# Value products of two groups of four heads accumulated in one PSUM bank

**Trace summary.** One profiled execution on the slowest core, in us unless ns is written; L12 is line 12 of the kernel. 1 busy time (PEld: TensorE's weight loads), 2 busy tenths in 40 slices (PEclk: granted clock), 3 DMA queues, 4 the chain that ended last, 5 costly groups with the idle time before them and its releaser, 6 DMA issues.

```text
span 2558.5 us, 102575 instructions
## 1 busy us (share of the span) xinstructions
PE 2237.2 (87%) x44398; PEld 1405.0 (55%) x44398; DVE 1764.9 (69%) x5525; ACT 1442.5 (56%) x2646; POOL 1042.2 (41%) x1261
## 2 busy tenths in 40 slices
PE   2689999999999999999998888887888777888983
PEld 1345565656555656565555445786644444437872
DVE  6777888787878888888888774224677767852212
ACT  0257777777777777777755555342244434554441
POOL 6233434343434343434455554333244554452135
PEclk9789999999999999999988889999998888889997
DMA  4244433333433433433222203575522221206774
GB/s 117 82 137 118 128 117 123 114 124 113 127 117 116 130 107 119 125 121 110 78 68 69 83 25 107 166 227 161 150 62 66 62 68 60 61 18 194 218 211 111
DMA packets 162531, 288.76 MB, mean 113 GB/s; under 512 B 28504, under 2 KB 116312, under 8 KB 160344
## 3 DMA queue, kind: packets, MB, share of 16 engines
q1 hardware_dynamic: 153696, 264.23, 33.9%
q0 software_dynamic: 8384, 17.97, 2.6%
HBM read 227.33 MB, written 95.96 MB: 126 GB/s over the span
## 4 chain that ended last, share of the span: by engine, by line
PE 67%; DVE 14%; ACT 6%; issue 4%; POOL 3%; DMA 2%; another core or an unknown queue 2%; SPq 2%; POOLq 0%; ACTq 0%; DVEq 0%
PE bank L484 25%; PE bank L650 11%; PE bank L604 10%; PE bank L794 5%; DVE mx L1287 4%; PE bank L804 4%; PE bank L668 3%; PE bank L491 2%; ACT L915 1%; PE bank L612 1%; ACT big L885 1%; DVE xs L1186 1%; ACT fhT L915 1%; ACT OT L891 1%
## 5 line engine op out<-in xcount | busy, mean ns | idle before, releaser
L885 ACT ACTIVATE big<-bank 128x512 f32<-128x512 f32 x1600 | 900.2, 597 | 599.6 <-PE bank L484 518.5
L1287 DVE TENSOR_REDUCE mx<-bank 128x16 f32<-128x512 f32 (+1 forms) x1440 | 895.0, 653 | 290.5 <-PE bank L612 242.2
L1583 POOL TENSOR_SCALAR_AFFINE_SELECT big<-big 128x768 f32<-128x768 f32 (+1 forms) x640 | 397.6, 644 | 853.5 <-ACT big L885 853.4
L484 PE MATMUL bank<-QS,KS 99*32 99x128 bf16 (+3 forms) x10240 | 655.5, 312 | 32.4 <-ACT big L885 21.4
L604 PE MATMUL bank<-KS,QS 96*32 96x512 bf16 (+15 forms) x10240 | 592.9, 294 | 67.7 <-DVE mx L1287 40.0
L650 PE MATMUL bank<-big,V 128*9 128x512 f32 (+3 forms) x5120 | 445.3, 451 | 19.8 <-POOL big L1583 9.4
L604 PEld LDWEIGHTS bank<-KS,QS 96*32 96x32 bf16 x10240 | 249.9, 99 | 307.9 <-issue 155.1
L484 PEld LDWEIGHTS bank<-QS,KS 99*32 99x32 bf16 x10240 | 222.9, 99 | 201.0 <-ACT big L885 86.9
L612 PE MATMUL bank<-mask_a,ident_b 128*32 128x64 bf16 (+1 forms) x5760 | 309.6, 196 | 1.7 <-issue 1.7
L952 ACT ACTIVATE big<-bank,big 128x256 f32<-128x256 f32 x368 | 150.6, 471 | 247.7 <-PE bank L794 206.7
L650 PEld LDWEIGHTS bank<-big,V 128*9 128x9 f32 x5120 | 131.5, 92 | 167.9 <-issue 103.7
(11 more groups left out here) (216 smaller groups left out, 2732.0 us busy)
## 6 DMA issues: line engine op xcount, KB each, us to landing
big<-e_pack SPq DMA_DIRECT2D x92, 578.0 KB
QS<-part_scr SPq DMA_DIRECT2D x480, 96.0 KB
KS<-part_scr SPq DMA_DIRECT2D x480, 96.0 KB
part_scr<-parts SPq DMA_DIRECT2D x80, 384.0 KB
x_rows<-in_alibi SPq DMA_DIRECT2D x47, 384.0 KB, 4.8
y_rows<-in_alibi SPq DMA_DIRECT2D x47, 384.0 KB, 5.1
big<-x_rows SPq DMA_DIRECT2D x92, 128.0 KB
y_rows<-big SPq DMA_DIRECT2D x92, 128.0 KB
```

The costliest lines, as they stand in the source:

```text
L484: last = mm(out[c:c + 32], stationary[:, c:c + 32], moving, start=start, stop=stop)
L885: A(dst, src, ACT.Exp).then_inc(exp_done, 1)
L1287: v.tensor_reduce(mx[:, quad, k, 0:w], src, axis=AX.X, op=ALU.max).then_inc(a_used, 1)
L1583: g.affine_select(out=blocks, in_=blocks, compare_op=ALU.is_ge, fill=0.0, base=0, pattern=[[0, n], [1, P]], channel_multiplier=-1).then_in ...
```

**Starting point.**

| What | Value |
|---|---|
| Time, median of 3 runs | 2507.29 us |
| Span of the profiled execution | 2558.5 us |
| TensorE busy, share of the span | 2237.2 us, 87% |
| VectorE busy | 1764.9 us, 69% |
| ScalarE busy | 1442.5 us, 56% |
| GpSimd busy | 1042.2 us, 41% |
| Mean granted TensorE clock | 0.933 |

**Reference program.**

```python
qkv = x @ Wi.T + bi
q, k, v = jnp.split(qkv, 3, axis=-1)      # each to (B, 16 heads, 512, 8)
scores = jnp.einsum('bhqd,bhkd->bhqk', q, k) / math.sqrt(HD) + mask[None]
attn = jax.nn.softmax(scores, axis=-1)
out = jnp.einsum('bhqk,bhkd->bhqd', attn, v)
out = out.transpose(0, 2, 1, 3).reshape(B, T, D)
return out @ Wo.T + bo
```

**Patch.** V holds 18 columns per head: 8 values, the one, and 9 zeros. A product's stationary side is a window of 18 columns: for an even quad the head's own columns and the zeros behind them, for an odd quad the zeros of the head before and then its own columns. So an even quad adds to partitions 0 to 8 of each block of 32 and an odd quad to partitions 9 to 17, and both add zero to the other's. Two quads accumulate in the bank before ScalarE copies it, OT has two halves in place of four quads, and a transpose group of four covers two tiles of rows (four 128x128 transposes for two tiles where there were eight). The normalisation runs twice per job, each time one reciprocal of 32 sums and two multiplications. `attnT` now lies in the storage of `attn`. A branch for jobs beyond the fortieth, with its constant `mask_b`, is taken out.

```diff
-        V = [sb(f"V{i}", [P, TT, H, HD + 1]) for i in range(3)]
+        V = [sb(f"V{i}", [P, TT, H, WINDOW]) for i in range(3)]
...
-                        if j > 0 or g > 0:
-                            pe.wait_ge(ot_done, QUADS * (b + j) + g)
...
+                        if g % 2 == 0 and (j > 0 or g > 0):
+                            pe.wait_ge(ot_done, HALVES * (b + j) + g // 2)
...
                         for h in range(4):
-                            last = mm(bankPV[32 * h:32 * h + HD + 1, kt * P:T], V[(b + j) % 3][:, kt, 4 * g + h, :],
+                            col = WINDOW * (4 * g + h) - VONE * (g % 2)
+                            last = mm(bankPV[32 * h:32 * h + WINDOW, kt * P:T],
+                                      V[(b + j) % 3][:, kt, :, :].rearrange("p h c -> p (h c)")[:, col:col + WINDOW],
                                       Pq[g % 2][:, h, KT_COL[kt]:KT_COL[kt] + T - kt * P],
-                                      start=(kt == 0), stop=(kt == TT - 1))
+                                      start=(g % 2 == 0 and kt == 0), stop=(g % 2 == 1 and kt == TT - 1))
...
-                        pe.wait_ge(norm_done, TT * (b + j) + t)
-                    for g in range(QUADS):
-                        last = nc.tensor.transpose(bankR[:, g * P:(g + 1) * P], OT[:, g, t * P:(t + 1) * P], ident[:])
+                        pe.wait_ge(norm_done, 2 * (b + j) + 1)
+                    for n in range(2):
+                        t = 2 * u + n
+                        for f in range(HALVES):
+                            at = (2 * n + f) * P
+                            last = nc.tensor.transpose(bankR[:, at:at + P], OT[:, f, t * P:(t + 1) * P], ident[:])
...
-                    sums = (7, 9, 11, 13)
+                    sums = (7, 11)
...
-                    sums = (6, 10, 11, 13)
+                    sums = (6, 10)
...
-                def evac_ot(b, j, g):
-                    act.wait_ge(pv_done, QUADS * (b + j) + g + 1)
...
-                    A(OT[:, g, :], bankPV[:], ACT.Copy).then_inc(ot_done, 1)
+                def evac_ot(b, j, f):
+                    act.wait_ge(pv_done, QUADS * (b + j) + 2 * (f + 1))
...
+                    A(OT[:, f, :], bankPV[:], ACT.Copy).then_inc(ot_done, 1)
...
-                for g, rel, pos in ((3, -1, 5 if rope_job else 3), (0, 0, 20), (1, 0, 26 if rope_job else 29), (2, 0, 35 if rope_job else 39)):
+                for f, rel, pos in ((1, -1, 5 if rope_job else 3), (0, 0, 26 if rope_job else 29)):
...
+                    ch.link(v.reciprocal(both, heads[:, :, :, :, HD]))
+                    ch.end()
+                    if u == 0 and j > 0:
+                        dve.wait_ge(o_ready, b + j)
+                    rows = attn[:, 2 * u:2 * u + 2, :].rearrange("p t (f g h d) -> p (t f) g h d", f=HALVES, g=2, d=HD)
+                    for n in range(2):
+                        last = v.tensor_tensor(rows[:, :, n, :, :], heads[:, :, :, n, 0:HD],
+                                               both[:, :, :, n].unsqueeze(3).broadcast_to([P, 2 * HALVES, 4, HD]), ALU.mult)
...
-                extras += [(lambda b, j, t=t: normalise(b, j, t), -1, (8 + 2 * t if rope_job else (7, 10, 12, 13)[t], 0)) for t in range(TT)]
+                extras += [(lambda b, j, u=u: normalise(b, j, u), -1, (pos, 0)) for u, pos in enumerate((8, 12) if rope_job else (7, 12))]
```

**After the run.** The edit saved 1.1% of the run time.

The kernel after the change takes 2478.51 us (median of 4 runs, 2474.91 to 2483.81) against 2507.71 us before (median of 4 runs): 29.2 us less, ratio 0.9889, 95% interval 0.9873 to 0.9905. The time lies 1.5 us inside the upper end of the range, and the gain is half of the 57 us that were forecast.

The account below looks back on a forecast made before the run. The prediction took TensorE to bound the first attention stage and share the pace with VectorE in the rope stage. From 48, 5.8 and 18 us it stated about 65 us, took 57 us after new waits: 2450 us, range 2426 to 2480 us.

Parts of the forecast that it names:

- The bound: First attention stage, 32 of 40 jobs: TensorE, busy 1174.62 of 1200.00 us, sets the pace; removed work comes off almost whole.
- The term that was mis-sized: Whole kernel: of about 65 us that could go, some turns into waits for VectorE's maxima (40.0 us already), leaving 57 us.
- The terms named: First stage: 48 us for transpose groups, 5.8 us for waits on the OT copy; rope stage: 18 us.
- The price of a group: First stage: each removed group of four transposes frees about 0.75 us; two fewer in each of 32 jobs are 48 us.
- The wait for the OT copy: First stage: products of odd quads no longer wait for the OT copy, 5.8 us in all.
- Eighteen columns: Value products: stationary side grows from 9 to 18 columns; its loads overlap the matmuls, so nothing is counted for it.
- The rope stage: Sixteen fewer transpose groups, some 11 us, and halved waits for normalised rows (31.6 us in all): 18 us together.
- The feared slowing: First stage: granted clock falls from 0.99 to 0.94 under denser TensorE work, adding some 70 us, end near 2520 us; slower 0.04.

**Why the gain was half of what was forecast.**

**The main cause.** In an encoder job the removed transposes and the vanished wait for the OT copy free 1.76 us of TensorE's stream, and TensorE gives 0.95 us of it back at once, in a wait for VectorE's maxima a few matmuls further on: the period went from 42.82 to 42.01 us, not to 41.06. The runs show that this wait is what limits the gain. With four transposes put back just ahead of it the period stayed at 42.02 us, and the waits for maxima between 200 and 1202 us shrank from 15.0 us (24 pieces) to 0.8; with the same four some positions earlier, ahead of VectorE's V copy, which itself waits for TensorE (0.42 us), the waits stayed at 14.4 us and the period rose to 42.71 us.

**The bound was read off right, but for the kernel before only.** The prediction reasoned that TensorE, busy 1174.62 of 1200 us in the encoder, sets the pace, so that what leaves its stream comes off the end almost whole. That holds for 0.81 of the 1.76 us. VectorE, with 999 us of work in the same stretch, looks as if it had slack, and over the whole job it has. But at positions 11 to 15 of a job the V copy, the normalisation, a cast and the maxima come in a burst, and before the change TensorE did two groups of transposes there in which VectorE kept up. Before, the maximum was ready 0.79 us ahead of need; after, TensorE waited 0.62 us for it. The change itself made VectorE's part of this later by 0.29 us: normalising two tiles in one piece takes 0.87 us ahead of that maximum, one tile took 0.57.

**The term that was mis-sized.** The prediction let about 65 us go and took off some 8 us, without working them out, for what turns into waits for VectorE's maxima. This is the step that failed. TensorE's waits for maxima grew by 40.5 us over the whole kernel, from 40.0 to 80.5 us, and in the even part of the encoder the loss is 0.95 us per job, an estimated 22 us in 23 jobs. It was to be seen in the trace of before: the timeline there shows VectorE without a gap from its V copy to its maxima while TensorE does its transposes. The terms named (48, 5.8 and 18 us) also add up to 71.8 us and not to 65, so the forecast dropped some 7 us more than it said; that slip brought it nearer to the outcome.

**A second chain lies just behind.** Cutting the V copy to a quarter in the kernel after changed the period by 0.03 us, and moving the second cast three positions later changed it by 0.01; both at once gave 0.40 us (0.23 us by the mean of 23 periods). In the kernel before, the shorter V copy gave nothing (42.81 us). The cast lasts 0.42 us with GpSimd idle; begun while GpSimd's subtraction runs it lasts 0.48 us in the kernel after and 0.90 us in the one with the short V copy, and ends 0.28 to 0.29 us after the subtraction. The Trainium skill, page "SBUF — State Buffer", section "Who interferes with whom", says that a VectorE cast in a two-port mode and a GpSimd operation exclude each other for a whole instruction. The trace agrees with its 0.42 and 0.90 us, if the cast runs in such a mode, which no run here shows. The rest, 0.55 us between 41.61 and 41.06, stays open; TensorE still waited 0.23 us for the same maximum, and the normalisation of two tiles in one piece, 0.29 us later to end than one tile was, is the candidate, argued and not tried.

**The price of a group was right.** The prediction took 0.75 us for each group of four transposes that goes. Side by side, TensorE's starts move by 0.70 and 0.69 us, and a group put back ahead of VectorE's V copy cost 0.70 us per job. Part of that is luck: the idle 0.20 and 0.17 us that the prediction added to the 0.66 us stand in the rows of the weight loads, and TensorE's matmuls run there without a gap.

**The wait for the OT copy was worth more than its row.** It was listed at 5.8 us in all, 0.18 us each. At the place where it stood the lead grew by 0.36 us, an estimated 11 us in 32 jobs. The new wait of 0.62 us likewise cost 0.81 us of the lead. That the difference is lost overlap with the matmuls ahead is argued, not shown.

**Eighteen columns cost nothing, as said.** The load of V's stationary side went from 90 to 98 ns (medians) and the matmul from 451 to 452 ns (means), and up to position 11 the jobs of before and after run alike to 0.01 us. The Trainium skill, page "TensorE: Matmul & The Clock Gate", section "LDWEIGHTS (loading the stationary operand)", gives a load as about the number of columns over 1.2 in ns. By it nine columns more are an estimated 7.5 ns, which agrees with the 8 ns measured for the growth; the load itself, 90 ns for nine columns, is far above the 7.5 ns that it would give.

**The rope stage gave little.** 18 us were forecast. From the V copy of its first job to that of its last the kernel after takes 419.3 us. The kernel before with only the encoder's V copy shortened, which I take for before here because its trace is undisturbed, takes 419.0 us. Behind that last V copy, up to the last job's transposes of the normalised rows, the kernel after takes 139.0 us against 143.0, so the stage gave 3.7 us in all. Of the 31.6 us of waits of the transposes for the normalised rows, which the prediction put into this stage, only 10.8 us stood in it; the other 20.8 us stood in six late encoder jobs, between 1246 and 1534 us. In the rope stage these waits are gone, but about as much came back as waits for maxima (4.8 to 12.6 us) and for GpSimd (11.1 to 14.2 us). Waits of TensorE in that stage, first the kernel of before with the shorter V copy in the encoder:

```profile
PE bank L650 <- POOL big L1584: 11.1, 7, 2.1
PE bank L668 <- DVE attn L1329: 10.5, 5, 2.3
PE bank L604 <- DVE mx L1288: 4.8, 5, 1.6
```

and then the kernel after, in which the transposes' wait is no longer among the long ones:

```profile
PE bank L649 <- POOL big L1586: 14.2, 12, 2.1
PE bank L610 <- DVE mx L1290: 12.6, 14, 2.1
```

TensorE did not set the pace alone in this stage (busy 337 of 419 us in both). The forecast added TensorE's freed time there to a sum in which most of it didn't count; this is the second term that failed, 18 us forecast and 3.7 us measured.

**The sum.** The traces of the kernel after and of the undisturbed stand-in for before differ by 31.7 us (the medians of the real pair by 29.2). Of this, 19.7 us stand at the V copy of the last encoder job: 18.1 us come from the 23 middle periods (0.79 us each in the mean), 2.8 us from the other jobs, and 1.3 us are lost ahead of the first V copy. Another 6.8 us fall behind that V copy, up to the last encoder job's transposes of the normalised rows (162.0 us became 155.2; 154.3 to 158.1 in the five other kernels with the change). There the waits for the normalised rows fell from 5.3 to 0.7 us; whether that is the reason was not tried. The rope stage gives 3.7 us, as said. The two stretches behind, with the experts, which the change doesn't touch, give 1.5 and 0.1 us, and the six kernels with the change spread by more than that among themselves (153.8 to 156.8 us, and 206.6 to 207.9 us). So the encoder gave some 26 us, of the 54 that were forecast for it.

**The feared slowing did not come.** The granted clock of the encoder stretch was 1.00 before and after, and 0.99 in both between 150 and 1350 us.

**What to carry to other kernels.**

An engine that is 98% busy, as TensorE here, sets the pace only until the next engine's densest spot is reached. Before pricing work that leaves it, lay the timeline of one period beside it, and ask at each removed piece how long ago the other engine had delivered what is needed next: that lead (here 0.79 us) is about what can be saved before a wait replaces it, less whatever the change itself puts in front of the other engine (here 0.29 us). And when relieving one suspect changes nothing, relieve two at once before dropping the theory, since two chains may end almost together.

**What the runs showed of the hardware that I had not expected.**

A VectorE cast of 128x512 from f32 to bf16 that takes 0.42 us alone grows when it is begun while a GpSimd subtraction of the same size runs. The kernels before and after have 37 such casts each; they took 0.42 to 1.37 us, and all but one ended 0.28 or 0.29 us after the subtraction, whenever they had started; giving VectorE its turn earlier only made the cast longer. A TensorE wait listed with 0.18 us cost 0.36 us of the stream, and one of 0.62 us cost 0.81.
